# A decoder layer's self-attention: fourfold masked q, mask and softmax out of PSUM, float32 probabilities times values

## The chip, the cores and the metric

The kernel runs on one core of one Trainium2 chip. The metric is the device time of one execution in microseconds (us). The engines are named as in the profile: PE (TensorE, with PEld for its weight loads), DVE (VectorE), ACT (ScalarE), POOL (GpSimd), SP (SyncE).

## The reference

One pre-norm decoder layer over 32 sequences of 64 tokens, 512 features: self-attention, cross-attention to a context, and a gated feed-forward block, each added to the residual. Only the self-attention is touched by the change. It is this, with 32 query heads of 16 features, 8 key and value heads (four query heads share one), and within 64 tokens a causal mask:

```
x = x + attn(layernorm(x))
q, k, v = split(h @ w_qkv.T + b_qkv)          # 32 / 8 / 8 heads of 16
q, k = rope(q), rope(k)
scores = where(causal, q @ k.T / 16, finfo.min)
ctx = softmax(scores) @ v
out = ctx @ w_dense.T + b_dense
```

## The kernel before

All work before the cross-attention that matters here is in `self_attention`. The 2048 tokens go in four groups of 512 (eight sequences). Matmuls reach float32 precision by splitting: an operand is held as a high and a low half, and `split3` (L112 to 116) issues three matmuls: high by high, high by low, low by high.

For each group: layer norm (steps ln, lnT, ln_lo), one projection for v (v, v32, v_turn), and eight projections of 128 rows, alternately q and k for four pairs of key/value heads (proj). In a projection the two halves of the rotation lie on partitions 0 to 63 and 64 to 127. Per projection ACT copies the two halves swapped (L599, L600), DVE multiplies by cosine and sine (rope, L701, L703), POOL adds the two (L645), ACT writes the high half in half precision (L607) and POOL the low half (rope_lo, L652).

The attention of a group is 16 units; a unit is one pair of key/value heads' one member, and half of the group's tokens: 512 columns of 64-key score rows on 128 partitions (two query heads by 64 queries). A projection's 128 rows hold eight query heads, so for each head a copy of q is made in which the other heads' rows are zero: `mask_heads` multiplies by a column of 0 and 1, four instructions for the high half on DVE (L708) and four for the low half on ACT (L611). The scores of a unit are then 24 matmuls of 64 columns over 128 rows into one PSUM bank (two banks, taken in turn). POOL fills a block with the lowest float (fill, L657), DVE copies the scores over it where the causal mask allows (L717) and takes the maximum (L720), POOL subtracts it (L663), ACT takes the exponential (L616). PE turns the block (turn, L532), ACT and DVE split the turned block into halves (L621, L724), and PE multiplies it by the values, 24 matmuls of 17 columns (pv; the seventeenth column, of ones, gives the sum), which DVE divides by (norm, L733, L739). Four times per group the result is turned (dense), split (L626, L747), multiplied by the output weights (y) and added to the residual (L752).

The order is written out by hand. A turn has 16 steps, numbered 5 to 20; in step s every engine goes through the same list of kinds, in this order: norm, turn (unit s-1), fill (s+1), split_pT and pv (s-2), softmax (s), v_turn, score (s+1), mask (s+2), rope_lo, v, v32, lnT, rope, dense, ln, ln_lo, y, proj. Units are counted modulo 16, and a turn works on the attention of one group and on the projections of the next: the layer norm in steps 5 to 9, v in 9, the eight projections in steps 10, 11, 11, 13, 14, 15, 17 and 18, their rope one step later; dense in 16 to 19, y in 17 to 20. Each engine goes through its list in order, and waits on semaphores. There is one turn ahead with projections only (the prologue), three turns in a loop, and one behind with attention only (the epilogue).

The cross-attention, which is not changed, has a product of a mask with the identity (L1239), exponentials of 64 columns with a bias (L1324) and a float32 product of probabilities and values (L1264).

Of the kernel before, what the change touches and what calls it, by code (L numbers as in the profile page):

```python
# [16 lines left out]
F32 = mybir.dt.float32  # L17
# [101 lines left out]
def build(nc, io, out):  # L119
# [3 lines left out]
    with outer:  # L123
# [45 lines left out]
        causal = at("causal", F0 + 0.5, [S], I32)  # L169
        bd_row = at("bd_row", F0 + 1.25, [D], F32)  # L170
# [8 lines left out]
        with ExitStack() as ctx:  # L179
# [84 lines left out]
            def _(v):  # L264
# [34 lines left out]
                nc.vector.tensor_copy(ident_b[:, :], ident[:, :])  # L299
                nc.vector.tensor_scalar(mask_b[:, :], mask_i[:, :], 0.0, FILL_X, ALU.is_equal, ALU.mult).then_inc(sind.sem, 1)  # L300
# [31 lines left out]
def self_attention(nc, at, io, m):  # L332
# [14 lines left out]
    r16 = {n: at(n, A0 + 4 * i, [4 * GT], F16) for i, n in enumerate(("qa_h", "qa_l", "ka_h", "ka_l"))}  # L347
# [5 lines left out]
    va_h = at("va_h", A1 + 8, [GROUP * G * VW], F16)  # L353
    va_l = at("va_l", A1 + 9.125, [GROUP * G * VW], F16)
# [5 lines left out]
    qm_h = at("qm_h", ER, [2 * 2048], F16)  # L360
    qm_l = at("qm_l", ER + 8, [2 * 2048], F16)

    pr = at("pr_a", ER + 16, [4 * 512], F32)
    pt_h = at("pta_h", ER + 24, [4 * 512], F16)
    pt_l = at("pta_l", ER + 28, [4 * 512], F16)

    with ExitStack() as ctx:
# [9 lines left out]
        s_vp, s_v32, s_vt, s_vh, s_vl = sig("a_v_psum", 1), sig("a_v", 1), sig("a_v_turned", 1), sig("a_v_hi", 1), sig("a_v_lo", 1)  # L377
        s_qp = sig("a_proj_psum", 8)
        s_sw, s_t1, s_t2, s_r = sig("a_swapped", 8), sig("a_cos_term", 8), sig("a_sin_term", 8), sig("a_roped", 8)
        s_rh, s_rl = sig("a_roped_hi", 8), sig("a_roped_lo", 8)  # L380
        s_qmh, s_qml = sig("a_q_masked_hi", 16), sig("a_q_masked_lo", 16)
        s_S = sig("a_scores_psum", 16)
        s_fill, s_pred, s_mx, s_sub = sig("a_filled", 16), sig("a_causal", 16), sig("a_max", 16), sig("a_less_max", 16)
        s_exp, s_T, s_ones = sig("a_exp", 16), sig("a_pT_psum", 16), sig("a_v_ones", 0)
        s_ph, s_pl, s_O = sig("a_pT_hi", 16), sig("a_pT_lo", 16), sig("a_o_psum", 16)
# [15 lines left out]
        for s in range(FIRST, FIRST + UNITS):  # L401
# [9 lines left out]
            unit("fill", -1)  # L411
            unit("split_pT", 2)
# [5 lines left out]
            unit("mask", -2)  # L418
# [19 lines left out]
        def readers(kind, n):  # L438
            return {"lnT": (s_xl, n), "v": (s_v32, n), "v_turn": (s_vl, n), "proj": (s_t1, n), "dense": (s_cl, n), "y": (s_xr, n)}[kind]
# [42 lines left out]
        def _(pe):  # L482
            start(pe, s_xp, s_vp, s_vt, s_qp, s_S, s_T, s_O, s_cp, s_Y)

            def step(i, kind, n, bank, use):
# [26 lines left out]
                if kind == "score":  # L512
                    j, u, g, ring = n // 4, n // 2 % 2, n % 2, n // 2 % 2
                    pe.wait_ge(s_qmh.sem, s_qmh.at(i, n))
                    pe.wait_ge(s_qml.sem, s_qml.at(i, n))
                    if n % 4 == 0:
                        pe.wait_ge(s_rl.sem, s_rl.at(i, 2 * j + 1))
                    pe.wait_ge(s_pred.sem, s_pred.back(i, n, 2))
                    for t in range(2):
                        for hp in range(2):  # L520
                            for b in range(2):
                                q = ring * 2048 + (t * 2 + b) * 512 + (4 * g + 2 * hp) * S
                                kk = j * GT + (2 * u + t) * P + b * S
                                last = split3(nc, psS[n % 2][:, COL(t, hp, b):COL(t, hp, b) + S],
                                              qm_h[:, q:q + P], qm_l[:, q:q + P],
                                              r16["ka_h"][:, kk:kk + S], r16["ka_l"][:, kk:kk + S], True, True)
                    last.then_inc(s_S.sem, 1)
                if kind == "turn":
                    pe.wait_ge(s_exp.sem, s_exp.at(i, n))
                    pe.wait_ge(s_pl.sem, s_pl.back(i, n, 2))  # L530
# [4 lines left out]
                if kind == "pv":  # L535
                    j, u, g = n // 4, n // 2 % 2, n % 2
                    pe.wait_ge(s_pl.sem, s_pl.at(i, n))
                    if n == 0:
                        pe.wait_ge(s_vl.sem, s_vl.at(i, 0))
# [3 lines left out]
                    for t in range(2):  # L543
                        for hp in range(2):
                            for b in range(2):
# [4 lines left out]
                                last = split3(nc, psO[b][:, o:o + VW], pt_h[rows, c:c + P], pt_l[rows, c:c + P],  # L550
                                              va_h[rows, vc:vc + VW], va_l[rows, vc:vc + VW], True, True)
# [19 lines left out]
        def mask_heads(engine_op, half, qm, n):  # L571

            j, u, g, ring = n // 4, n // 2 % 2, n % 2, n // 2 % 2
            src = r16[half][:, j * GT + u * 256:j * GT + (u + 1) * 256].rearrange("p (c q) -> p c q", q=S)
            dst = qm[:, ring * 2048:(ring + 1) * 2048].rearrange("p (c h q) -> p c h q", h=8, q=S)
            for h in range(4 * g, 4 * g + 4):
                last = engine_op(dst[:, :, h, :], src, m["hmask"][:, h:h + 1])
            return last

        @block.scalar  # L580
        def _(act):
            start(act, s_xh, s_vh, s_sw, s_rh, s_exp, s_ph, s_ch, s_qml)

            def step(i, kind, n, bank, use):
# [5 lines left out]
                if kind == "v_turn":  # L590
                    act.wait_ge(s_vt.sem, s_vt.at(i, 0))
                    act.wait_ge(s_O.sem, s_O.at(i, -1))
                    act.wait_ge(s_ones.sem, s_ones.at(0, 1))
                    nc.scalar.activation(features(va_h), turned(bank[use]), ACT.Copy).then_inc(s_vh.sem, 1)
                if kind == "proj":
# [3 lines left out]
                    nc.scalar.activation(sw[0:64, o:o + GT], bank[use][64:128, :], ACT.Copy)  # L599
                    nc.scalar.activation(sw[64:128, o:o + GT], bank[use][0:64, :], ACT.Copy).then_inc(s_sw.sem, 1)  # L600
                if kind == "rope":
                    o, j = (n % 2) * GT, n // 2
                    dst = r16["qa_h" if n % 2 == 0 else "ka_h"]
                    act.wait_ge(s_r.sem, s_r.at(i, n))
                    act.wait_ge(s_S.sem, s_S.at(i - 1, 4 * j + 3))
                    act.wait_ge(s_qmh.sem, s_qmh.at(i - 1, 4 * j + 3))
# [1172 lines left out]
```

## Time and profile before

| | |
|---|---|
| median of 3 runs | 2124.65 us (2119.97 to 2127.39) |
| the profiled execution | 2124.25 us, its span 2122.5 us |
| busy over the span | PE 86%, DVE 68%, ACT 54%, POOL 32% |
| mean granted TensorE clock | 0.922 |

A busy share is an average over stages; the self-attention lies between about 54 and 545 us of the span (three loop turns between 117 and 472.9). Matmuls are pipelined and their ends are modelled, so starts are better to read than durations. A timeline's row gives the start, how long the merged instructions took, the engine, the line, the operation, out<-in by the program's names, sizes, and the count, and in brackets the engine's idle time just before.

### The profile page before, as it was taken

To read this page: it belongs to the slowest core of one execution; us is meant where nothing else is said; L and a number is where in the kernel's file an instruction comes from. 1 tells how busy PE (TensorE), PEld (TensorE's weight loads), DVE (VectorE), ACT (ScalarE), POOL (GpSimd) and SP (SyncE) were. 2 spreads that over 40 slices of the span, in tenths; PEclk is the share of its full clock that TensorE was granted. 3 is DMA by queue.
4 is the path that set the end of the run, shared out by engine and by line. 5 is a ranking of instruction groups with operands and counts; after the bars stand their busy time and mean duration, and the time that the engine had idled before them with its cause. 6 is when DMAs were issued, how large, how long until landed. Compare 5 with 4: busy or idle time off the path is not lost. (4 is left out here: it accounts for less than half of the span.)

```text
span 2122.5 us, 36664 instructions
## 1 busy us (share of the span) xinstructions
PE 1833.2 (86%) x12128; PEld 1372.0 (65%) x12128; DVE 1435.3 (68%) x2299; ACT 1135.7 (54%) x2779; POOL 688.5 (32%) x606
## 2 busy tenths in 40 slices
PE   3767676866799959999999999999999968999998
PEld 2556565655677747777777777777777744555555
DVE  6698887968544555556656566665566657878776
ACT  2556464645444436555556555565555536666664
POOL 0444343432022212222222222222222204666665
PEclk9768787875899979999999999999999979999999
DMA  6000000000432221111102011110110021111102
GB/s 201 1 2 1 2 1 1 2 1 2 139 116 105 89 87 40 31 40 40 40 10 62 17 44 35 40 40 30 40 40 20 11 80 31 41 50 40 40 0 80
DMA packets 80907, 89.56 MB, mean 42 GB/s; under 512 B 10800, under 2 KB 55984, under 8 KB 80688
## 3 DMA queue, kind: packets, MB, share of 16 engines
q1 hardware_dynamic: 75824, 86.85, 12.8%
q10 hardware_dynamic: 4992, 1.49, 0.3%
q8 instruction: 58, 0.95, 0.2%
q14 instruction: 33, 0.27, 0.0%
HBM read 67.34 MB, written 20.97 MB: 42 GB/s over the span
## 5 line engine op out<-in xcount | busy, mean ns | idle before, releaser
L1356 POOL TENSOR_TENSOR swx<-swx,sinx 128x512 f32<-128x512 f32 x128 | 165.7, 1295 | 276.2 <-ACT swx L1307 276.2
L114 PE MATMUL psX<-wo_h,ot_h 128*128 128x512 f32 x512 | 209.3, 409 | 38.1 <-DVE x_res L1417 38.1
L1324 ACT ACTIVATE pr_x<-psX,mx_x 128x64 f32<-128x64 f32 x512 | 152.7, 330 | 136.9 <-DVE mx_x L1397 136.6
L114 PE MATMUL psX<-xtx_h,wq_h 128*128 128x512 f32 x512 | 214.1, 418 | 3.9 <-issue 3.9
L1362 POOL TENSOR_TENSOR pr_x<-pr_x,rinv_x 128x512 f32<-128x512 f32 x64 | 66.9, 1046 | 455.8 <-DVE rinv_x L1403 455.8
L1315 ACT ACTIVATE q_h<-t1x 128x512 f16<-128x512 f32 x128 | 80.8, 631 | 238.0 <-DVE t1x L1385 238.0
L115 PE MATMUL psX<-xtx_l,wq_h 128*128 128x512 f32 x512 | 201.9, 394 | 0.0
L116 PE MATMUL psX<-xtx_h,wq_l 128*128 128x512 f32 x512 | 201.8, 394 | 0.0
L115 PE MATMUL psX<-wo_l,ot_h 128*128 128x512 f32 x512 | 200.3, 391 | 0.0
L116 PE MATMUL psX<-wo_h,ot_l 128*128 128x512 f32 x512 | 200.0, 391 | 0.0
L1591 PE MATMUL psF<-xtf_h,wgu 128*128 128x512 f16 x448 | 173.8, 388 | 7.2 <-issue 2.8
L1592 PE MATMUL psF<-xtf_l,wgu 128*128 128x512 f16 x448 | 172.8, 386 | 0.0
L1379 DVE TENSOR_TENSOR t1x<-psX,cosx 128x512 f32<-128x512 f32 x128 | 88.5, 692 | 104.3 <-ACT swx L1307 104.3
L708 DVE TENSOR_SCALAR qm_h<-qa_h,small 128x256 f16<-128x256 f16 x256 | 152.8, 711 | 0.0
L1391 DVE TENSOR_TENSOR q_l<-t1x,q_h 128x512 f16<-128x512 f32 x128 | 88.6, 693 | 89.3 <-ACT q_h L1315 89.3
L114 PEld LDWEIGHTS psX<-wo_h,ot_h 128*128 128x128 f32 x512 | 96.5, 188 | 78.6 <-DVE ot_l L1411 37.3
L1385 DVE TENSOR_TENSOR t1x<-t1x,swx 128x512 f32<-128x512 f32 x128 | 136.9, 1069 | 0.0
L1417 DVE TENSOR_TENSOR x_res<-psX,x_res 128x512 f32<-128x512 f32 x128 | 87.9, 686 | 66.9 <-PE psX L116 66.9
L663 POOL TENSOR_TENSOR pr_a<-pr_a,mx_a 128x512 f32<-128x512 f32 x64 | 66.8, 1044 | 200.0 <-DVE mx_a L720 200.0
L114 PEld LDWEIGHTS psX<-xtx_h,wq_h 128*128 128x128 f32 x512 | 97.5, 190 | 31.0 <-issue 14.5
L1324 ACT ACTIVATION_READ_ACCUMULATOR pr_x<-psX,mx_x 128x1 f32 x512 | 113.6, 222 | 0.0
L116 PEld LDWEIGHTS psX<-xtx_h,wq_l 128*128 128x128 f32 x512 | 97.1, 190 | 21.9
(201 smaller groups left out, 5248.1 us busy)
## 6 DMA issues: line engine op xcount, KB each, us to landing
v_scratch<-v_out SPq DMA_DIRECT2D x32, 256.0 KB, 2.2
k_scratch<-k_out SPq DMA_DIRECT2D x32, 256.0 KB, 2.5
stage_x<-in_wq SPq DMA_DIRECT2D x32, 256.0 KB, 2.7
k_x<-k_scratch SPq DMA_DIRECT2D x32, 256.0 KB, 3.3
v_x<-v_scratch SPq DMA_DIRECT2D x32, 256.0 KB, 3.4
stage_x<-in_wo SPq DMA_DIRECT2D x32, 256.0 KB, 2.8
x_res<-in_x SPq DMA_DIRECT2D x4, 1024.0 KB, 13.8
ctx_in<-in_ctx SPq DMA_DIRECT2D x16, 256.0 KB, 3.8
```

The lines of the kernel that those rows point to most:

```text
L114: nc.tensor.matmul(out, wh, xh, start=first, stop=False)
L115: nc.tensor.matmul(out, wh, xl, start=False, stop=False)
L116: return nc.tensor.matmul(out, wl, xh, start=False, stop=last)
L708: mask_heads(lambda dst, src, h: nc.vector.tensor_scalar(dst, src, h, None, ALU.mult), "qa_h", qm_h, n).then_inc(s_qmh.sem, 1)
L1324: last = nc.scalar.activation(pr[:, o:o + S], psS[n][:, c * S:(c + 1) * S], ACT.Exp, bias=mx[:, n * 8 + c:n * 8 + c + 1], accum_out=sums[: ...
L1356: nc.gpsimd.tensor_tensor(sw[:, o:o + GT], sw[:, o:o + GT], sinx[:, c:c + GT], ALU.mult).then_inc(s_t2.sem, 1)
L1379: nc.vector.tensor_tensor(t1[:, o:o + GT], psQ[n % 2][:, :], cosx[:, c:c + GT], ALU.mult).then_inc(s_t1.sem, 1)
L1385: nc.vector.tensor_tensor(t1[:, o:o + GT], t1[:, o:o + GT], sw[:, o:o + GT], ALU.add).then_inc(s_r.sem, 1)
L1391: nc.vector.tensor_tensor(lo, t1[:, o:o + GT].rearrange("p (c q) -> p c q", q=S), hi, ALU.subtract).then_inc(s_rl.sem, 1)
L1417: nc.vector.tensor_tensor(xr(y), psY[n % 2][:, :], xr(y), ALU.add).then_inc(s_xr.sem, 1)
L1591: nc.tensor.matmul(bank[:, :], w[:, wc:wc + P], xt_h[:, c:c + GT], start=True, stop=False)
L1592: nc.tensor.matmul(bank[:, :], w[:, wc:wc + P], xt_l[:, c:c + GT], start=False, stop=True).then_inc(s_z.sem, 1)
```

## The change

The partitions of q and k are laid out anew, so that the four query heads of one key/value head lie together on 64 partitions: within each 64, the first half of the rotation on 32 partitions and the second on the next 32. The swap of halves is then between neighbouring 32s, and is made by four copies instead of two. A masked q has room for four heads, not eight, and is kept for all four pairs; ACT writes the four masked high halves straight from the rotated q (with the scale 1/16 in the mask), and DVE writes the four low halves. `mask_heads`, the plain q halves and the step mask are gone. A unit's scores are on the 64 partitions of its key/value head.

The causal mask is added by a matmul ahead of the scores: identity times a row of 0 and a large negative number (`causal_b`, made once in the setup), into the same bank. Softmax reads PSUM: DVE takes the negated maximum; for even units ACT takes eight exponentials of 64 columns with the maximum as a bias; for odd units DVE adds the negated maximum into SBUF and ACT takes one exponential. POOL's fill and subtraction are gone. The turned probabilities and the values stay in float32, and the product is one plain float32 matmul in place of three; the splits (L724, L691) are gone.

```diff
 score:
-    pe.wait_ge(s_qmh.sem, s_qmh.at(i, n))
-    pe.wait_ge(s_qml.sem, s_qml.at(i, n))
-    pe.wait_ge(s_pred.sem, s_pred.back(i, n, 2))
+    rows = slice(g * 64, (g + 1) * 64)
+    if g == 0:
+        pe.wait_ge(s_exp.sem, s_exp.back(i, n, 2))
+    else:
+        pe.wait_ge(s_sub.sem, s_sub.back(i, n // 2, 1))
+    nc.tensor.matmul(psS[n % 2][:, :], m["ident_b"][:, :], cm, start=True, stop=False)
...
-    qm_h[:, q:q + P], qm_l[:, q:q + P], r16["ka_h"][:, kk:kk + S], r16["ka_l"][:, kk:kk + S], True, True)
+    qm_h[rows, q:q + P], qm_l[rows, q:q + P], ka_h[rows, kk:kk + S], ka_l[rows, kk:kk + S],
+    False, (t, hp, b) == (1, 1, 1))
 pv:
-    last = split3(nc, psO[b][:, o:o + VW], pt_h[rows, c:c + P], pt_l[rows, c:c + P],
-                  va_h[rows, vc:vc + VW], va_l[rows, vc:vc + VW], True, True)
+    last = nc.tensor.matmul(psO[b][:, o:o + VW], pt[rows, c:c + P], va[rows, vc:vc + VW],
+                            start=True, stop=True)
 ACT, proj:
-    nc.scalar.activation(sw[0:64, o:o + GT], bank[use][64:128, :], ACT.Copy)
-    nc.scalar.activation(sw[64:128, o:o + GT], bank[use][0:64, :], ACT.Copy).then_inc(s_sw.sem, 1)
+    for r in range(4):
+        last = nc.scalar.activation(sw[32 * r:32 * r + 32, o:o + GT],
+                                    bank[use][32 * (r ^ 1):32 * (r ^ 1) + 32, :], ACT.Copy)
 ACT, rope:
-    nc.scalar.activation(dst[:, j * GT:(j + 1) * GT], t1[:, o:o + GT], ACT.Copy).then_inc(s_rh.sem, 1)
+    if n % 2 == 0:
+        for h in range(HPG):
+            last = nc.scalar.activation(head(qm_h, j, h), batches(t1[:, o:o + GT]), ACT.Copy,
+                                        scale=m["hmask"][:, h:h + 1])
+    else:
+        nc.scalar.activation(ka_h[:, j * GT:(j + 1) * GT], t1[:, o:o + GT], ACT.Copy).then_inc(s_rh.sem, 1)
 ACT, softmax:
-    nc.scalar.activation(pr[:, o:o + 512], pr[:, o:o + 512], ACT.Exp, scale=SCALE_SELF).then_inc(s_exp.sem, 1)
+    if n % 2 == 0:
+        for c in range(8):
+            last = nc.scalar.activation(pr[:, o + c * S:o + (c + 1) * S], psS[0][:, c * S:(c + 1) * S],
+                                        ACT.Exp, bias=mx[:, k:k + 1])
+    else:
+        nc.scalar.activation(pr[:, o:o + 512], pr[:, o:o + 512], ACT.Exp).then_inc(s_exp.sem, 1)
 DVE, rope_lo of q:
+    for h in range(HPG):
+        last = nc.vector.scalar_tensor_tensor(head(qm_l, j, h), batches(t1[:, o:o + GT]),
+                                              m["hmask"][:, h:h + 1], head(qm_h, j, h), ALU.mult, ALU.subtract)
 DVE, softmax:
-    nc.vector.copy_predicated(v3, cm, psS[n % 2]...).then_inc(s_pred.sem, 1)
-    nc.vector.tensor_reduce(mx..., v3, AX_X, ALU.max).then_inc(s_mx.sem, 1)
+    nc.vector.tensor_reduce(top, p3, AX_X, ALU.max, negate=True).then_inc(s_mx.sem, 1)
+    if n % 2 == 1:
+        nc.vector.tensor_tensor(pr..., p3, top..., ALU.add).then_inc(s_sub.sem, 1)
```

## Rows read from the trace of the kernel before

**Rows 1.** Stretch, us, busy us (count) of PE, PEld, DVE, ACT, POOL; clock, DMA share, GB/s.
```profile
54.00:117.00 63.00, 44.01 (x364) 35.66 (x364) 42.91 (x72) 34.80 (x67) 33.57 (x33) 0.80 0.00 1
353.40:472.90 119.50, 84.98 (x1024) 69.57 (x1024) 99.61 (x184) 62.94 (x129) 48.20 (x52) 0.79 0.00 1
480.00:510.00 30.00, 21.04 (x366) 17.00 (x364) 29.66 (x63) 18.98 (x43) 11.24 (x16) 0.50 0.01 2
```
**Rows 2.** Groups of one loop turn (353.4 to 472.9): count, busy us, mean ns, idle before.
```profile
L708 DVE TENSOR_SCALAR qm_h<-qa_h,small 128x256 f16<-128x256 f16 x64 | 39.6, 722 | 0.0
L611 ACT ACTIVATE qm_l<-qa_l,small 128x256 f16<-128x256 f16 x64 | 27.0, 494 | 0.0
L663 POOL TENSOR_TENSOR pr_a<-pr_a,mx_a 128x512 f32<-128x512 f32 x16 | 16.7, 1044 | 56.6 <-DVE mx_a L720 56.6
...
L717 DVE COPY_PREDICATED pr_a<-causal,psA 128x512 f32<-128x512 int32 x16 | 11.7, 731 | 0.0
L724 DVE TENSOR_TENSOR pta_l<-psA,pta_h 128x512 f16<-128x512 f32 x17 | 11.5, 679 | 0.4 <-ACT pta_h L621 0.4
...
L621 ACT ACTIVATE pta_h<-psA 128x512 f16<-128x512 f32 x16 | 9.5, 592 | 8.7 <-PE psA L532 8.6
...
L599 ACT ACTIVATE swa<-psA 64x512 f32<-64x512 f32 x8 | 4.8, 594 | 12.4 <-PE psA L116 12.3
```
**Rows 3.** Waits of 100 to 510: who waited for whom, us, times, longest.
```profile
PE psA L114 <- DVE pta_l L724: 61.0, 34, 4.9
```
**Rows 4.** PE timeline: the transposes of unit 4 in two turns.
```profile
351.66 0.60 PE L532 MATMUL psA<-ident,pr_a 128*128 128x128 f32 x4
...
471.09 0.60 PE L532 MATMUL psA<-ident,pr_a 128*128 128x128 f32 x4
```
**Rows 5.** DVE timeline of that turn: first and eighth rope.
```profile
394.63 0.75 DVE L701 SCALAR_TENSOR_TENSOR t1a<-psA,small,cos_a 128x512 f32<-128x512 f32 x1 [1.02 <-ACT swa L600]
...
456.94 0.74 DVE L701 SCALAR_TENSOR_TENSOR t1a<-psA,small,cos_a 128x512 f32<-128x512 f32 x1
```
**Rows 6.** The cross-attention's line L1324: ns min/median/max, first and last start.
```profile
L1324 ACT ACTIVATE pr_x<-psX,mx_x x512: 305/327/405, 799.8 to 1706.2; 128x64 f32<-128x64 f32 x171
```
**Rows 7.** PE timeline: scores and values at both clocks, a transpose's duration.
```profile
269.69 0.19 PE L114 MATMUL psA<-va_h,pta_h 64*128 64x17 f16 x2
...
270.08 0.20 PE L114 MATMUL psA<-ka_h,qm_h 128*128 128x64 f16 x1
...
270.80 0.47 PE L114 MATMUL psA<-xta_h,wqk_h 128*128 128x512 f32 x1
...
281.21 0.27 PE L532 MATMUL psA<-ident,pr_a 128*128 128x128 f32 x1
...
286.41 0.24 PE L114 MATMUL psA<-ka_h,qm_h 128*128 128x64 f16 x1
...
287.37 0.78 PE L114 MATMUL psA<-xta_h,wqk_h 128*128 128x512 f32 x1
```
**Rows 8.** Cross-attention: mask product, float32 loads (ns min/median/max), a timeline row; a group's row.
```profile
L1239 PE MATMUL psX<-mask_b,ident_b x64: 389/390/615, 797.1 to 1701.7; 128*128 128x512 bf16 x64
...
L1264 PEld LDWEIGHTS psX<-pt_x,v_x x512: 182/187/333, 807.6 to 1712.4; 64*128 64x128 f32 x171
...
1302.27 1.14 PE L1264 MATMUL psX<-pt_x,v_x 64*128 64x256 f32 x8
...
L114 PEld LDWEIGHTS psA<-va_h,pta_h 64*128 64x128 f16 x512 | 21.6, 96 | 80.6 <-DVE pta_l L724 64.7 <-DVE ona L739 12.1 <-issue 3.9
```
**Rows 9.** DVE timeline of the prologue: first and sixth rope.
```profile
71.88 0.75 DVE L701 SCALAR_TENSOR_TENSOR t1a<-psA,small,cos_a 128x512 f32<-128x512 f32 x1 [3.43 <-ACT swa L600]
...
93.80 0.74 DVE L701 SCALAR_TENSOR_TENSOR t1a<-psA,small,cos_a 128x512 f32<-128x512 f32 x1
```
**Rows 10.** DVE timeline of the epilogue: the splits of two units, two apart.
```profile
485.93 0.68 DVE L724 TENSOR_TENSOR pta_l<-psA,pta_h 128x512 f16<-128x512 f32 x1
...
494.40 0.68 DVE L724 TENSOR_TENSOR pta_l<-psA,pta_h 128x512 f16<-128x512 f32 x1
```

More of the change, by code:

```diff
@@ L529, in step @@
                     pe.wait_ge(s_exp.sem, s_exp.at(i, n))
-                    pe.wait_ge(s_pl.sem, s_pl.back(i, n, 2))
+                    pe.wait_ge(s_pt.sem, s_pt.back(i, n, 2))
                     for c in range(4):
@@ L569, in _, with head, batches @@
             program(pe, step)
[L571 to L578, printed above, removed]
+        def head(qm, j, h):
+            return qm[:, j * 2048:(j + 1) * 2048].rearrange("p (c h q) -> p c h q", h=HPG, q=S)[:, :, h, :]
+        def batches(ap):
+            return ap.rearrange("p (c q) -> p c q", q=S)
         @block.scalar
         def _(act):
-            start(act, s_xh, s_vh, s_sw, s_rh, s_exp, s_ph, s_ch, s_qml)
+            start(act, s_xh, s_va, s_sw, s_rh, s_exp, s_pt, s_ch)
             def step(i, kind, n, bank, use):
@@ L592, in step @@
                     act.wait_ge(s_O.sem, s_O.at(i, -1))
-                    act.wait_ge(s_ones.sem, s_ones.at(0, 1))
-                    nc.scalar.activation(features(va_h), turned(bank[use]), ACT.Copy).then_inc(s_vh.sem, 1)
+                    act.wait_ge(s_ones.sem, s_ones.at(0, 0))
+                    nc.scalar.activation(features(va), turned(bank[use]), ACT.Copy).then_inc(s_va.sem, 1)
                 if kind == "proj":
@@ L601, in step @@
                 if kind == "rope":
                     o, j = (n % 2) * GT, n // 2
[L603 removed]
                     act.wait_ge(s_r.sem, s_r.at(i, n))
                     act.wait_ge(s_S.sem, s_S.at(i - 1, 4 * j + 3))
[L606 to L612 removed]
+                    if n % 2 == 0:
+                        for h in range(HPG):
+                            last = nc.scalar.activation(head(qm_h, j, h), batches(t1[:, o:o + GT]), ACT.Copy,
+                                                        scale=m["hmask"][:, h:h + 1])
+                        last.then_inc(s_rh.sem, 1)
+                    else:
+                        nc.scalar.activation(ka_h[:, j * GT:(j + 1) * GT], t1[:, o:o + GT], ACT.Copy).then_inc(s_rh.sem, 1)
@@ L704, in step @@
                                                    ALU.add, ALU.mult).then_inc(s_t2.sem, 1)
-                if kind == "mask":
-                    v.wait_ge(s_rl.sem, s_rl.at(i, n // 4 * 2))
-                    v.wait_ge(s_S.sem, s_S.back(i, n, 4))
-                    mask_heads(lambda dst, src, h: nc.vector.tensor_scalar(dst, src, h, None, ALU.mult), "qa_h", qm_h, n
-                               ).then_inc(s_qmh.sem, 1)
+                if kind == "rope_lo" and n % 2 == 0:
+                    o, j = (n % 2) * GT, n // 2
+                    v.wait_ge(s_rh.sem, s_rh.at(i, n))
+                    for h in range(HPG):
+                        last = nc.vector.scalar_tensor_tensor(head(qm_l, j, h), batches(t1[:, o:o + GT]),
+                                                              m["hmask"][:, h:h + 1], head(qm_h, j, h),
+                                                              ALU.mult, ALU.subtract)
+                    last.then_inc(s_ql.sem, 1)
@@ L1731 @@
     p = np.arange(P)
-    half, head, d8 = p // 64, p % 64 // 8, p % 8
+    half, head, d8 = p % 64 // 32, p // 64 * 4 + p % 32 // 8, p % 8
     g = lambda j: 2 * j + head // HPG
@@ L1740 @@
                              for gh in range(2) for par in range(2)])
-    swap = (p + 64) % P
+    swap = p ^ 32
     b = a["L0_attn_b_qkv"]
     bq, bk = b[q_rows].reshape(4, P).T, b[k_rows].reshape(4, P).T
-    hmask = (head[:, None] == np.arange(8)[None, :]).astype(np.float32)
+    hmask = (head[:, None] % 4 == np.arange(8)[None, :]).astype(np.float32) * np.float32(SCALE_SELF)
     iota = (p[:, None] + P * np.arange(4)[None, :]).astype(np.float32)
```

114 lines of the change are left out of this document (45 added, 69 removed).

## The prediction

> **What bounds the kernel now.** I read the page's busy shares first, then the busy times by stretch, the instruction groups of one turn, and last the timelines of single engines. Only the self-attention stage is touched; the stages behind it start after it, so what it gains or loses reaches the end in full. The stage is five parts: a prologue (54 to 117), three loop turns of some 119 us, and an epilogue (472.9 to 545) [rows 1]. In the third loop turn VectorE (DVE) is busy 99.6 of 119.5 us, TensorE (PE) 85.0 at a mean granted clock of 0.79, ScalarE (ACT) 62.9, GpSimd (POOL) 48.2. In the epilogue's middle (480 to 510) DVE is busy 29.66 of 30 us: there it is the bound, with PE at 0.50 of its clock.
>
> The groups of one turn [rows 2] say on what: 64 mask products (L708) 39.6 us, 16 masked copies out of PSUM (L717) 11.7, 17 splits of the turned probabilities (L724) 11.5. L708 has a mean of 722 ns, but the four of one step take 1.68 to 4.2 us in the DVE timeline. POOL waits 56.6 us of the turn for the maximum, and the waits of the stage [rows 3] show PE waiting 61.0 us for the split. So a unit goes from engine to engine, and DVE is late at most hops.
>
> Where in a turn? PE's transposes of unit 4 mark its start, 351.66 and 471.09 [rows 4], 119.4 us apart. The first rope of the next group starts on DVE at 394.63 and the eighth at 456.94 [rows 5]. So a turn is three stretches: A, 43.0 us of units with little else (steps 5 to 10); B, 62.3 us in which the eight q and k projections are rotated; C, 14.1 us to the next turn.
>
> **The change part by part.** *DVE, per turn.* Gone are L708 39.6, L717 11.7, L724 10.9 (16 at 0.68) and the split of v, 0.7: 62.9 us. New are eight subtractions of the maximum out of PSUM (about 0.69, as L724) 5.5, and four low halves of the masked q, four instructions each, at the 0.66 at which ropes of this size follow one another: 10.6. DVE falls to about 99.6 - 62.9 + 16.1 = 53 us and is no longer the bound.
>
> *ACT, per turn.* Gone are the 64 low masks L611, 27.0. New: the swap of the rotated halves becomes four copies of 32 partitions instead of two of 64. A copy of 512 columns costs 594 ns on 64 partitions (L599) and 592 on 128 (L621) [rows 2], so partitions don't count and 1.2 becomes 2.4 per projection, 8 times: +9.5 (0 if half the partitions were half the time, which these two rows speak against). The high q becomes four masked copies instead of one, each as a copy of 512 columns before (0.59, L621, 0.55 apart): 2.2 instead of 0.55, four times: +6.6. Eight of the sixteen exponentials become eight of 64 columns with their own bias. The nearest row is the cross-attention's L1324, 0.327 for the instruction alone [rows 6]; overlapped I take 0.25, bounds 0.2 and 0.33: 2.0 for eight, against 0.63: +11. ACT stays at 63 - 27 + 27 = 63 us, but these now stand on the rope's chain.
>
> *POOL.* Sixteen subtractions (16.7), the fills and the low halves of q go, and with them two hops per unit; the rope's addition stays.
>
> *PE, per unit.* The scores keep 24 matmuls of 64 columns on 64 rows: 18 took 0.96 at the half clock (286.41 to 287.37), 24 took 0.72 at the full one (270.08 to 270.80) [rows 7]; I expect no change, since neither the columns nor the count change. The mask product, 512 columns, is a row that the cross-attention has (L1239, 0.390 with its drain; 0.22 apart): +0.22, or 0.43 at half clock. The probabilities times values were 24 half-precision matmuls in 0.39 (269.69 to 270.08), the two row halves side by side. They become eight float32 matmuls, and the trace shows that one of those is issued as two passes: L1264 has 512 for 256 in the program, eight last 1.14 us with 256 columns each [rows 8]. With 17 columns a pass should cost its weight load. Four float32 transposes take 0.60 [rows 4], the last 0.27 of it [rows 7], so they are 0.11 apart: 8 passes per half, halves side by side, 0.9 us; all 16 in line 1.8. I take 0.9, since the halves ran side by side in both kinds of row; at half clock about double. A unit on PE is then transposes 0.6, values 0.9, mask 0.22, scores 0.72, small gaps 0.25: 2.7 us at the full clock (before: 2.0), 4.7 at half.
>
> The half-precision load of 64x128 lasts 96 ns in the trace and the float32 one 187 [rows 8]: by durations twice as much. The Trainium skill, "TensorE: Matmul & The Clock Gate", Weight-path perf modes, says that the fast weight load is only for types other than float32 and reads four blocks of columns at once. By the durations sixteen loads would take about 16/24 x 2 x 0.39 = 0.5 us, by the rule four times the rate, about 1.0; the 0.11 above agrees with the rule, and over 64 units the two differ by some 30 us of PE. The sum below goes by the 0.11.
>
> *Waits.* A score's PSUM bank was free once DVE had copied it; now it is held until the exponentials two units before have read it (even units) or the subtraction has (odd). PE waits there in order, and behind the scores stand the dense product, the projection and, next step, the transposes. The bank of an even unit comes free 0.55 + 2.0 after ACT turns to it, in the step ahead of the one that needs it, so by the step lengths below the scores don't wait. On DVE the low half of q waits for ACT's four masked copies; behind it stands the next rope, and that is counted in B.
>
> *Stretch A after.* An odd unit's step is bound by PE, 2.7. An even unit's by ACT: copy of the turned block 0.55, eight exponentials 2.0, and 0.85 until the transposes are back, 3.4. Three pairs 18.3; four layer-norm transposes 2.2; the v and the first projection 2 x 2.73 (twelve matmuls, 0.23 apart), less 1.4 beside exponentials, 4.1; the first swap 2.5. That is 27 at the full clock; at half clock everywhere 6 x 4.7 + 4.4 + 10.2 + 2.5 = 45. PE is nearly gapless in it, and I allow 4 us at the half clock: 31. Gain 43 - 31 = 12.
>
> *Stretch B after.* The chain of one projection: swap (ACT) 2.4, rope (DVE) 1.4, addition (POOL) 1.3, high half (ACT) 0.55 for k, 2.2 for q, four hops 0.3. From rope to rope: first to second 7.8; third 2.2 (a swap only); fourth 10.6 (an even unit's copy and exponentials 2.6, PE 5.5, swap 2.5); fifth 6.0; sixth 8.4 (q's high half, and its low half ahead on DVE); seventh 15.5 (addition, copies, maximum, exponential and v 7.6, dense product and projection 5.5, swap 2.4); eighth 11.8. Sum 62.3: what DVE's masks gave up, the longer copies take. With 3 for the half clock after PE's idle times, a loss of 3. The bounds: -8 if the clock holds and exponentials take 0.2, +9 at 0.33 and the half clock.
>
> *Stretch C after.* The dense product no longer waits behind the split: 0.75 + 2.75 + 2.7 + 2.75 + 2.3 for the half clock = 11.3 against 14.1. Gain 2.8.
>
> *Prologue.* The same chains without units to overlap with: the first six ropes lie between 71.88 and 93.80 [rows 9], 21.9 us, with nothing of DVE's masks in the way. Each swap adds 1.2 (six, with the one ahead of the first rope), each of the three q's high halves up to 1.65, and 1.2 of it is hidden: +11.
>
> *Epilogue.* Two units take 8.47 us (485.93 to 494.40) [rows 10]; after, 3.4 + 2.7 and a hop, 6.2, at the full clock, 9.4 at half. Five pairs: 11 saved or 5 lost; I take 8 saved, as the waits of [rows 3] that broke PE's work there are gone.
>
> Sum: 3 x (12 - 3 + 2.8) = 35 gained in the loop, 11 lost ahead, 8 gained behind: -32. The profiled execution took 2124.25 (span 2122.5), a hair from the median 2124.65, so 2124.25 - 32 = 2092 us. The setup's one new mask row of 64 columns is under 0.3 us.
>
> For q's masked copies, the Trainium skill, "ScalarE: Activation LUTs", What ACT_TABLE_LOAD costs, adds about 93 ns for a scale read from memory; no 512-column row here has one. By it the twelve copies on loop chains that I count would cost 3 x 4 x 4 x 0.09 = 4.5 us more, 2096.
>
> **The rivals.**
> 1. *PE keeps its clock, ACT's chain shrinks.* For it: in the windows of [rows 1] PE falls to 0.79 because it waits for DVE, and those waits go. Against: stretch B leaves PE idle behind ACT's exponentials. Then A gives 16, B 8, C 5, three times 29, the epilogue 11, the prologue still costs 11: 2037.
> 2. *PE becomes the bound at the half clock.* Place: the float32 weight loads and the mask product in every unit of A and of the epilogue; it decides once a unit on PE lasts longer than the present 4.24 us, that is at the half clock (4.7). For it: the epilogue ran at 0.50 with PE busy 21.04 of 30 us. Then A loses 2, B 9, C gives 0, three times 11; epilogue 5, prologue 11: 2124 + 49 = 2173.
> 3. *It comes to nothing.* A gains 7, B loses 5, C gives 1: 9 in the loop, and the prologue takes it: 2124 within 6.
> That the masks might not leave the path is not open: L708 and L611 are gone from the program.
>
> **How the numbers follow.** A measurement of this kernel can tell about 0.3%, 6.4 us, from no change. Forecast (2092, its own range 2070 to 2115) 0.5; rival 1 0.2; rival 2 0.18; rival 3 0.12. Faster: 0.5 + 0.2 = 0.70; same 0.12; slower 0.18. The range 2045 to 2140 leaves out the end of rival 1 and most of rival 2, about 2 in 10.
>
> **What would show it.** DVE at about 53 us per turn; a turn of 107 to 109 us, stretch A near 31, B near 65, with ACT's swaps and masked copies ahead of each rope; the first six ropes 31 to 33 us apart. Per unit the float32 values 0.9 at the full clock. A clock near 1.0 in A says rival 1, 0.5 with PE gapless rival 2. The forecast is wrong if the 64-column exponentials follow at over 0.33, or if the float32 halves don't run side by side.

## The result and the profile after

The changed kernel takes 2147.18 us (median of four runs, 2139.08 to 2162.58), the kernel before 2124.93: a ratio of 1.0117, 95% interval 1.0093 to 1.014. The change made the kernel slower, by about 22 us; the prediction was 2092, 32 us faster. The profiled execution of the changed kernel is its fastest run, 2139.08 us with a span of 2137.3, 14.8 more than before.

The page of the changed kernel, its busy line and its clock line:

```profile
PE 1910.5 (89%) x11680; PEld 1430.0 (67%) x11680; DVE 1268.0 (59%) x2008; ACT 1135.8 (53%) x2859; POOL 573.9 (27%) x461
...
PEclk8777887875799989999999999999999979999999
```

DVE fell from 68 to 59%, as meant. The self-attention is in slices 2 to 11 of the clock line: the granted clock is at 0.7 to 0.8 in most of them, and at 0.5 in the epilogue's.

The last residual (DVE's x_res) starts at 555.1 for 539.5; behind it the span is 1582.2 us for 1583.0. So the whole difference of these two executions is in the stage. By the starts of the ropes and residuals (a turn ends here with a residual, in the prediction with the transposes of unit 4, which come 0.3 us earlier):

| us | before | after | change | predicted |
|---|---|---|---|---|
| eighth rope of the prologue | 110.0 | 125.7 | 15.7 lost | 11 lost |
| stretch A, turns 1 (from that rope), 2, 3 | 47.0, 42.6, 42.6 | 38.2, 29.5, 29.5 | 35.0 gained | 36 gained |
| stretch B, three turns | 61.4, 62.3, 62.3 | 71.2 each | 27.5 lost | 9 lost |
| stretch C, three turns | 14.3 to 14.5 | 15.4 each | 2.9 lost | 8.4 gained |
| epilogue behind C | 68.1 | 72.6 | 4.5 lost | 8 gained |

The third turn and the epilogue's middle of the changed kernel, by stretch (busy us and count of PE, PEld, DVE, ACT, POOL; then granted clock, DMA share, GB/s), answering to [rows 1]:

```profile
366.30:395.99 29.69, 28.06 (x357) 23.27 (x355) 15.83 (x34) 14.93 (x42) 5.06 (x4) 0.94 0.01 2
395.99:467.14 71.15, 59.47 (x482) 47.63 (x481) 35.56 (x65) 43.80 (x96) 12.40 (x10) 0.81 0.00 1
467.14:482.50 15.36, 12.60 (x87) 9.94 (x84) 4.66 (x10) 4.57 (x13) 2.44 (x2) 0.78 0.00 1
...
493.98:522.80 28.82, 28.82 (x271) 23.45 (x272) 8.53 (x21) 10.04 (x33) 0.00 (x0) 0.50 0.01 2
```

In the epilogue PE is now busy 28.82 of 28.82 us at 0.50 of its clock: there it is the bound, where DVE was. In B no engine is full, and the clock is 0.81. The ropes of that turn on DVE (L693 answers to L701 of [rows 5]) show where B became long:

```profile
406.29 0.75 DVE L693 SCALAR_TENSOR_TENSOR t1a<-psA,small,cos_a 128x512 f32<-128x512 f32 x1 [0.76 <-ACT swa L600]
...
420.59 0.75 DVE L693 SCALAR_TENSOR_TENSOR t1a<-psA,small,cos_a 128x512 f32<-128x512 f32 x1 [4.80 <-ACT swa L600]
...
434.67 0.75 DVE L693 SCALAR_TENSOR_TENSOR t1a<-psA,small,cos_a 128x512 f32<-128x512 f32 x1
453.57 0.75 DVE L693 SCALAR_TENSOR_TENSOR t1a<-psA,small,cos_a 128x512 f32<-128x512 f32 x1 [2.20 <-ACT swa L600]
467.14 0.75 DVE L693 SCALAR_TENSOR_TENSOR t1a<-psA,small,cos_a 128x512 f32<-128x512 f32 x1 [1.55 <-ACT swa L600]
```

Third to fourth 14.3 us (10.6 predicted), sixth to seventh 18.9 (15.5), seventh to eighth 13.6 (11.8); the other four are within 0.4 of the prediction. In the PE timeline of the fourth interval, first a unit that follows a projection without a wait, then the unit ahead of the fourth rope (the idle time ahead of it in brackets), the first product of its projection, and the transposes behind that:

```profile
401.53 0.60 PE L534 MATMUL psA<-ident,pr_a 128*128 128x128 f32 x4
402.06 1.07 PE L552 MATMUL psA<-v_a,pt_a 64*128 64x17 f32 x16
403.06 0.39 PE L519 MATMUL psA<-causal_b,ident_b 128*128 128x512 bf16 x1
...
408.57 1.11 PE L534 MATMUL psA<-ident,pr_a 128*128 128x128 f32 x4 [4.32 <-ACT pr_a L621]
409.61 1.90 PE L552 MATMUL psA<-v_a,pt_a 64*128 64x17 f32 x16
...
413.37 0.79 PE L114 MATMUL psA<-xta_h,wqk_h 128*128 128x512 f32 x1
...
417.97 0.60 PE L534 MATMUL psA<-ident,pr_a 128*128 128x128 f32 x4
```

The clock falls to 0.50 (1.2 GHz) during the wait of 4.32 us for ACT's eight exponentials and stays there until 417.2, and the unit with its projection takes 9.4 us (408.57 to 417.97) where the full clock would take some 5.5, the figure of the prediction. The values take 1.00 us per unit at the full clock (402.06 to 403.06) and 1.83 at half, the mask product 0.32 and 0.54: PE's work was sized about right, its clock was not.

In stretch C PE has a wait as well, at the values of unit 2, for the division of the unit pair before (DVE's ona):

```profile
474.15 1.07 PE L552 MATMUL psA<-v_a,pt_a 64*128 64x17 f32 x16 [2.76 <-DVE ona L731]
```

Behind it the clock is at 0.50 from 475.2 to 482.0, and the dense product takes 5.1 us (477.07 to 482.21) for the 2.8 of the one before the wait.

### The profile page after: what moved, and what is told of

It is laid out like the page before. It is cut to its first block and busy times, and to the rows that moved or that the text cites. A ratio compares the mean times of both kernels' runs of the same rounds, so it can differ in the third digit from the quotient of the medians.

```text
span 2137.3 us, 35075 instructions
## 1 busy us (share of the span) xinstructions
PE 1910.5 (89%) x11680; PEld 1430.0 (67%) x11680; DVE 1268.0 (59%) x2008; ACT 1135.8 (53%) x2859; POOL 573.9 (27%) x461
## 5 line engine op out<-in xcount | busy, mean ns | idle before, releaser
L114 PEld LDWEIGHTS psX<-xtx_h,wq_h 128*128 128x128 f32 x512 | 97.5, 190 | 30.9 <-issue 14.5
L654 POOL TENSOR_TENSOR t1a<-t1a,swa 128x512 f32<-128x512 f32 x32 | 40.9, 1279 | 280.0 <-DVE swa L695 280.0
L600 ACT ACTIVATE swa<-psA 32x512 f32<-32x512 f32 x128 | 75.2, 588 | 76.2 <-PE psA L116 74.7
## 6 DMA issues: line engine op xcount, KB each, us to landing
x_res<-in_x SPq DMA_DIRECT2D x4, 1024.0 KB, 13.6
```

The source lines that it names most:

```text
L114: nc.tensor.matmul(out, wh, xh, start=first, stop=False)
```

## The experiments

Three theories stood at the start. C: the clock after PE's waits is the loss. A: ACT's longer chain is. F: the float32 product makes PE the bound. The unread products that several runs add are this function of PE's, called ahead of its wait with a free bank; nothing that is computed changes (in the run on the kernel before, the row is one of `mask_b`):

```
def keep_busy(dst, count):
    row = m["causal_b"][:, :].rearrange("p (c k) -> p c k", c=1).to_broadcast([P, 8, S])
    for _ in range(count):
        nc.tensor.matmul(dst[:, :], m["ident_b"][:, :], row, start=True, stop=True)
```

**The swap in two copies.**

```diff
-for r in range(4):
-    last = nc.scalar.activation(sw[32 * r:32 * r + 32, o:o + GT],
-                                bank[use][32 * (r ^ 1):32 * (r ^ 1) + 32, :], ACT.Copy)
+for r in range(2):
+    last = nc.scalar.activation(sw[64 * r:64 * r + 64, o:o + GT],
+                                bank[use][64 * (r ^ 1):64 * (r ^ 1) + 64, :], ACT.Copy)
```

> The changed kernel (2147 us) with the swap of the rotated halves made by two copies of 64 partitions again (the halves then pair the wrong rows of the new layout, so this part of the computation is changed; the work is otherwise the same). Three theories. (C) Clock: after each long wait PE runs at the half clock (0.50), and the doubled projection, dense product and unit behind the wait are the loss. (A) ACT's chain: the longer swap, the masked copies and the 64-column exponentials on the way from rope to rope are the loss by themselves. (F) PE is the bound through the float32 product (1.00 us per unit at full clock, 1.83 at half) and the mask product. A says 1.2 us off each of 31 projections: 37 us, 2110, and the intervals at half clock keep their PE part. C says the same 37, and some 5 to 10 more where the shorter waits keep the clock: 2100 to 2105. F says under 10: 2137 or more.

Measured 2143.73 us (ratio 1.0081, 1.0053 to 1.011): 3.5 less than the changed kernel, with intervals that overlap: a miss for A and C alike, and by the time alone what F expected. Against F speaks the trace. The stretches A and B of its third turn, the columns as above:

```profile
354.90:392.10 37.20, 35.62 (x330) 29.34 (x327) 16.12 (x35) 14.02 (x40) 5.06 (x4) 0.68 0.01 1
392.10:454.90 62.80, 57.54 (x507) 45.88 (x506) 36.20 (x66) 36.63 (x83) 12.40 (x10) 0.86 0.00 1
```

B fell by 8.4 us, the 1.2 per projection that A and C expected, and A, in which only one swap takes part, grew by 7.7 at a clock of 0.68. What was left of the gain was lost behind the stage: 1599.3 us from the last residual to the end, for 1582.2. Two more places that take a gain back; both are followed up below.

**The values in half precision.**

```diff
-pt = at("pt_a", A0 + 8, [4 * 512], F32)
-va = at("v_a", A1 + 8, [GROUP * G * VW], F32)
+pt = at("pt_a", A0 + 8, [4 * 512], F16)
+va = at("v_a", A1 + 8, [GROUP * G * VW], F16)
```

> The changed kernel with the turned probabilities and the values in half precision, one pass and one fast load for each of the eight products of a unit (less precise). By 8 of the 24 products that took 0.39 us before [rows 7], a unit's values fall from 1.00 to 0.13 us at full clock, from 1.83 to 0.25 at half. F: most of the 64 units gain 0.9 to 1.6: some 75 us, 2070. C: the epilogue's eleven units at half clock gain 1.6 each, 17; stretch A 6 x 0.87 per turn, 16; of B and C some five units ahead of a projection, 15: together 48, 2099. A: only A and the epilogue, 33: 2114.

Measured 2102.49 us (0.989, 0.9852 to 0.9928), 45 less than the changed kernel: nearest to C's 48 (F expected 75, A 33). Between the two profiled executions it is 35: the epilogue gained 14.4, A 3.1 to 3.5 per turn, B 3, C 0.9. That B gains is C's; A's theory had nothing there.

**Unread products in the loop**, ahead of units 12 and 0 and of the values of unit 2.

```diff
+pe.wait_ge(s_pt.sem, s_pt.back(i, n, 2))
+keep_busy(psP[n % 2], {12: 12, 0: 12}.get(n, 0))
 pe.wait_ge(s_exp.sem, s_exp.at(i, n))
-pe.wait_ge(s_pt.sem, s_pt.back(i, n, 2))
...
 pe.wait_ge(s_pt.sem, s_pt.at(i, n))
+keep_busy(psP[n % 2], {2: 8}.get(n, 0))
```

> The changed kernel, and PE issues products whose result nothing reads (the 512-column mask product into a free bank of PSUM, 0.21 us each at full clock) in its three longest waits of a turn: 12 ahead of the transposes of units 12 and 0, 8 ahead of the values of unit 2. More work for PE, none less. C: the granted clock stays at 1.0 behind these waits; the fourth interval of B falls from 14.3 to about 10.6, the seventh from 18.9 to about 15.5, C from 15.2 to about 12.5, together 10 per turn: 2147 - 30 = 2117 (2105 to 2127). A: the waits are ACT's, nothing is gained: 2147 to 2152. F: PE is the bound and gets 32 x 0.21 to 0.43 us more per turn: 2167 to 2188.

Measured 2138.64 us (1.0061, 1.0034 to 1.0088), 8.5 less, where theory C had expected 30 and theory A nothing. The C stretches fell to 12.2 and B to 65.6 to 68.8, nearly as theory C had it; but A took 38.4 us in the second and third turn of the profiled execution, for 29.5, which returned 18.

**Unread products in the epilogue** (8 ahead of unit 5, 3 ahead of units 6 to 15, by the same call).

> The changed kernel with such unread products in the epilogue alone: 8 ahead of the transposes of unit 5, 3 ahead of each of units 6 to 15. C: the clock is kept at 1.0 from the first units on, a pair of units falls from 9.61 us to 6.5 to 7, five pairs gain 13 to 15: 2132. If the half clock stays all the same, each unit has 1.3 us more on PE: 2147 + 16 = 2163, which F expects as well. A: ACT's chain of 3.4 + 2.7 us sets the pair, so the time would not rise: 2147.

Measured 2132.97 us (1.0035, 1.0011 to 1.0059), 14 less, as C had it. Two stretches A of one execution, the second turn's and the third's, and the epilogue's middle:

```profile
250.40:288.80 38.40, 36.79 (x355) 30.38 (x353) 16.15 (x34) 15.11 (x42) 5.07 (x4) 0.69 0.00 1
375.40:404.80 29.40, 27.81 (x355) 23.01 (x353) 15.83 (x34) 14.92 (x41) 5.08 (x4) 0.94 0.01 2
...
497.00:525.00 28.00, 28.00 (x405) 21.50 (x404) 12.07 (x30) 14.42 (x46) 0.00 (x0) 1.00 0.01 2
```

The same instructions of one loop take 38.4 us at a clock of 0.69 and 29.4 at 0.94, in one execution. PE is busy some 95% of the time at either level, so it is not idle time that separates them. In the epilogue the clock is at 1.00 with 405 matmuls in 28 us, where the changed kernel had 271 in 28.8: more work, done sooner. From this the two-level theory L.

**Unread products everywhere**: those of both runs above, and 5 and 2 ahead of units 5 and 6 in the loop; together 39 per loop turn (the expectation counts 25).

> The changed kernel with unread products of 512 columns in every place where the clock fell: those of the loop run (12 ahead of the transposes of units 12 and 0, 8 ahead of the values of unit 2) and of the epilogue run (8, then 3 per unit), and 5 and 2 ahead of units 5 and 6 in the loop. Theory L, two levels: stretch A is one sequence that PE runs without gaps at either level, 29.5 us where the clock stays near 1.0 and 38.4 where it falls at the first units (both lengths were seen in the turns of one execution), and the epilogue likewise. L expects A at 29.5 to 31 in every turn, B 65.6 to 69, C 12.2, the end 16 shorter: 2139 - 3 x (3.2 + 2.4) - 16 = 2105. Rival W: the useless work costs as much as the clock gives (25 products more per loop turn, 5 us): 2125 or more.

Measured 2095.65 us (0.9858, 0.9812 to 0.9905): 52 less than the changed kernel, 1.4% under the one before, with everything computed as in the change. Stretches A, B, C of the third turn and the epilogue's middle; and PE's way through the fourth interval:

```profile
351.04:380.02 28.98, 28.14 (x363) 22.77 (x363) 15.82 (x34) 14.85 (x42) 5.07 (x4) 1.00 0.01 2
380.02:444.29 64.27, 56.38 (x509) 43.09 (x508) 35.55 (x65) 43.75 (x95) 12.44 (x10) 0.97 0.00 1
444.29:456.47 12.18, 11.15 (x88) 8.26 (x85) 4.65 (x10) 4.58 (x13) 2.44 (x2) 1.00 0.01 1
462.00:490.00 28.00, 28.00 (x415) 21.29 (x414) 11.50 (x29) 14.87 (x52) 0.00 (x0) 1.00 0.01 2
```
```profile
388.22 2.76 PE L484 MATMUL psA<-causal_b,ident_b 128*128 128x512 bf16 x12
392.62 0.66 PE L540 MATMUL psA<-ident,pr_a 128*128 128x128 f32 x4 [1.64 <-ACT pr_a L628]
...
395.33 0.50 PE L114 MATMUL psA<-xta_h,wqk_h 128*128 128x512 f32 x1
...
398.20 0.60 PE L540 MATMUL psA<-ident,pr_a 128*128 128x128 f32 x4
```

The wait for ACT is still there (twelve unread products and 1.64 us), and unit and projection behind it take 5.6 us (392.62 to 398.20) for 9.4. Theory L stands, and the clock alone made the changed kernel slower than the one before: only work was added here. Between the profiled executions B gained 20.6 us in three turns, C 9.5 and the epilogue 16.0. A gained nothing: in the first turn, where its clock is still at 0.80, it takes 41.3 us for 38.2.

**The same with the swap in two copies.**

> The run before it with the swap made by two copies of 64 partitions (the halves pair the wrong rows of the layout; the work is otherwise the same). Without the unread products this edit shortened B by 8.4 us per turn and A grew by 7.7. L: that was the clock of A, so here the 8.4 of B stay gained, and 3.6 ahead of the loop: 3 x 8.4 + 3.6 = 29 less than the run before it, about 2076. Rival O: A's growth comes from the shorter chain itself (units arrive later, PE waits for ACT): the gain is given back here too, 0 to 5 less, about 2102.

Measured 2091.51 us (0.983, 0.9798 to 0.9862), 4 less than with four copies. Inside the stage the last residual comes at 492.0 for 513.1, 21 sooner, but only in part as L had it. A in the second and third turn stays at 28.3 and 28.4 with the clock at 1.00, so its growth without the unread products was the clock, and O is out. B falls to 61.5 for 64.3, so of the 8.4 per turn only 2.8 stay. Without the unread products the shorter waits had also raised B's clock, from 0.81 to 0.86, which is held here already; how the rest divides is not shown (the fifth interval grew by 1.4). The other 13 of the 21 are 8.0 in the first turn's A (its clock at 0.95 for 0.80) and 4.9 ahead of the loop. Behind the stage the gain is gone: 1599.5 us to the end for 1579.7. Two turns of the cross-attention there, then ACT's timeline at its wait, and the queue of instruction loads (packets, MB) of the whole execution:

```profile
970.00:1208.70 238.70, 224.41 (x1362) 173.52 (x1361) 141.14 (x209) 131.49 (x418) 57.69 (x48) 0.99 0.12 35
```
```profile
1112.21 0.63 ACT L1283 ACTIVATE wo_h<-stage_x 128x512 fp32r<-128x512 f32 x1 [1.19 <-issue]
```
```profile
q14 instruction: 60, 0.49, 0.1%
```

In the run with four copies the same work (417 ACT instructions, 1360 matmuls) fits in 232.0 us. ACT stands 1.19 us for nothing that the profile names, about a third of the 3.3 us that a turn loses, and the queue has 60 packets for 30 in the changed kernel.

**The same with 32 copies of one column behind ACT's last step of the stage**, which put back the 32 instructions that the shorter swap took out.

```diff
 program(act, step)
+for c in range(32):
+    nc.scalar.activation(sw[0:32, c:c + 1], m["hmask"][0:32, 0:1], ACT.Copy)
```

> The run with unread products everywhere and the swap by two copies left the self-attention 21 us sooner than the one with four (last residual 492.0 against 513.1), and lost 20 of them in the stages behind, which nobody edited: the cross-attention took 119.4 us per loop turn for 116.2, with ACT idle 1.2 us at its copy of a weight for no reason that the profile names, and the queue of instruction loads had 60 packets for 30. Both kernels that were slow there had 32 ACT instructions fewer ahead of the cross-attention. Here 32 copies of one column follow ACT's last step of the self-attention, and nothing else changes. Theory I (where ACT's code lies decides whether its loop is loaded again in each turn): 30 packets again, 116.2 per turn, 2091.5 - 20 + 1 = 2073. Rival R (the stages behind are slower because the self-attention ended at another moment, by clock or by transfers): no change, 2088 to 2095.

Measured 2072.51 us (0.9763, 0.9738 to 0.9788), as theory I had it, with the two turns of the cross-attention in 232.0 us:

```profile
970.00:1202.00 232.00, 221.23 (x1360) 171.22 (x1360) 141.97 (x208) 131.10 (x416) 57.62 (x48) 1.00 0.12 36
```
```profile
q14 instruction: 30, 0.25, 0.0%
```

More ACT instructions, 19 us less. The 32 copies run from 487.8 to 490.8, before the last residual and while ACT has nothing else to do, so they delay nothing: where ACT's code lies decides. From the first exponential of the cross-attention to the last it is 906 us here and with four copies, and 922 to 924 in the three kernels with 32 ACT instructions less; whether the code is the cause in the other two as well was not tested. (This layout needs four copies, so the time is a measurement and no version to use.)

**Half precision with unread products.** The edit of the half-precision run on the kernel with unread products everywhere.

> The run before those with the probabilities and the values in half precision, one pass (less precise). Without the unread products this edit gained 45 us, of it 14 in the epilogue. L: most of that was PE at the half clock; at the held clock A gains 3 per turn, B and C 1 to 2, and the epilogue, bound by ACT's chain of 3.4 + 2.7 per pair, nothing: 10 to 18 less, 2105 - 14 = 2091. F (the float32 product is a cost of its own): the 45 again, 2060.

Measured 2079.81 us (0.9774, 0.9738 to 0.981), 16 less than with float32, as L had it, where the edit gained 45 without the unread products. How much of the 45 was clock is not shown exactly: the clock was not held in B here (0.87 in the third turn), and B took 65.9 to 67.9 us for 64.3, 8 us in three turns given back.

**The swap shared by ACT and DVE.**

```diff
 ACT, proj:
-for r in range(4):
+for r in range(2):
 DVE, rope, ahead of the rotation:
+v.wait_ge(s_qp.sem, s_qp.at(i, n))
+v.wait_ge(s_r.sem, s_r.back(i, n, 2))
+for r in (2, 3):
+    last = nc.vector.tensor_copy(sw[32 * r:32 * r + 32, o:o + GT],
+                                 bank["proj", n, 1][32 * (r ^ 1):32 * (r ^ 1) + 32, :])
```

> The run with unread products everywhere, and the swap shared: ACT copies two blocks of 32 partitions, DVE the other two at the same time, then the rope (everything is computed). DVE has 1.3 us more per projection, in which it waited for ACT anyway. L: each rope comes 1.1 us sooner, as in the run with two copies: 31 x 1.1 = 34 less at most, and A keeps its clock: 2075 to 2080. O: the gain is given back in A: 2100. If the two engines' copies hinder each other at the bank, 2105.

Measured 2141.95 us (1.0052, 1.0008 to 1.0096), 46 more: a miss. DVE in the third turn:

```profile
407.62 2.74 DVE L715 SCALAR_TENSOR_TENSOR qm_l<-t1a,small,qm_h 128x512 f16<-128x512 f32 x4 [2.78 <-ACT qm_h L616]
410.39 1.40 DVE L702 COPY swa<-psA 32x512 f32<-32x512 f32 x2
411.89 0.75 DVE L707 SCALAR_TENSOR_TENSOR t1a<-psA,small,cos_a 128x512 f32<-128x512 f32 x1
```

DVE's copies stand in its list behind its low halves of q, so they came after ACT's (from 407.61) and not beside them; whether two engines' copies hinder each other was not measured. Rope to rope 9.8 us for 8.1, B 71.3 for 64.3. Between the profiled executions 28 us are lost inside the stage and 23 behind it. It too has 32 ACT instructions less in its code, 70 packets in that queue, and 1602.6 us behind the stage.

**Every unit by the subtraction.**

```diff
 ACT, softmax:
-if n % 2 == 0:
-    for c in range(8):
-        last = nc.scalar.activation(..., psS[0][:, c * S:(c + 1) * S], ACT.Exp, bias=mx[:, k:k + 1])
-else:
+if True:
 DVE, softmax:
-if n % 2 == 1:
+if True:
```

> The run with unread products everywhere, and every unit takes the odd units' way: DVE adds the negated maximum into SBUF, ACT takes one exponential of 512 columns (0.62) instead of eight of 64 (1.75), everything is computed. Theory A (ACT's eight exponentials are on the rope's chain in B): four even units of B gain 1.1 less 0.7 for the subtraction each, 0.4 x 4 x 3 = 5, and C and the epilogue's pair (3.4 + 2.7) up to 1 each per even unit: 2095 - 8 = 2087. Rival: PE is the bound at the held clock (2.7 per unit) and nothing changes, 2095; it has 7 x 16 ACT instructions less, and if its code falls as in the runs with 32 less, 2107 to 2115 with 60 packets of instruction loads.

Measured 2105.06 us (0.9898, 0.9872 to 0.9923), 9 more than with the eight exponentials, with intervals that overlap, and neither A's 2087 nor the rival's 2095. Behind the stage nothing is lost (1579.6 us, 39 packets), so the rival on ACT's code is out. B takes 65.8, the first A 49.4 for 41.3 and the second 34.1 for 29.5, with the clock at 0.50 in places where it had been held. Whether that is the subtraction's hop or only unread products at the wrong places is not settled.

**The kernel before with unread products**, five ahead of the scores of each unit but the first two.

```diff
+keep_busy(psP[(n + 1) % 2], 5)
 pe.wait_ge(s_qmh.sem, s_qmh.at(i, n))
 pe.wait_ge(s_qml.sem, s_qml.at(i, n))
```

> The kernel before, with five unread products of 512 columns ahead of the scores of each unit. Theory D: before, DVE bounds most of a turn and PE's level matters only where PE alone stands ahead of a projection (fourth interval 12.0, seventh 18.6, eighth 11.5, stretch C): 2 to 4 us per turn, nothing in the epilogue, where DVE had no idle time: 2112 to 2122. Rival U (the held clock is worth the same in any kernel, the 44 us that it gave the changed one): 2080. If the products come in the way of the scores: 2125 to 2140.

Measured 2123.44 us (0.9983, 0.9966 to 1.0001): no difference shown, just over D's range and far from U's 2080. Third turn and epilogue:

```profile
352.10:470.20 118.10, 95.69 (x1108) 69.87 (x1108) 99.09 (x183) 62.91 (x129) 48.23 (x52) 0.88 0.01 1
481.00:510.00 29.00, 20.77 (x399) 14.10 (x393) 28.62 (x64) 18.57 (x42) 10.54 (x14) 1.00 0.01 2
```

The epilogue's clock is 1.00 for 0.50, and DVE is as busy as before (28.62 of 29 us): where DVE bounds, PE's level is worth nothing. It became worth something through the change.

**More unread products in the half-precision kernel**: 18 for 12 ahead of units 12 and 0.

> The run with half-precision values and unread products (2080) still had the clock at 0.50 for some 7 us behind the transposes of unit 12 and of unit 0 in each loop turn. Here 18 products instead of 12 stand ahead of each of the two. L: B falls from 67 to about 64 per turn, 3 x 3 = 9: 2071. Rival W: 18 products last 3.8 us at full clock and 7.7 at half, as long as the wait or longer, and delay the unit: 2080 to 2090.

Measured 2076.23 us (0.9772, 0.9756 to 0.9788); the interval overlaps that of the run with 12, and B is at 65.6 to 67.8 for the 64 that L expected: no gain shown, and neither expectation met.

## Why the prediction was wrong

The step that failed is the clock of PE, in three terms of the sum, and in one of them a wait beside it. Between the profiled executions the sum is off by 48 us: B 18.5, epilogue 12.5, C 11.3, prologue 4.7, A 1.

- *Stretch B*, "With 3 for the half clock after PE's idle times, a loss of 3": the loss was 8.9 to 9.8 per turn. The chain itself was right: with the clock held but for 3.4 us in the eighth interval, B is 64.3 for the 62.3 of the sum without half clock, and third to fourth rope 10.5 for 10.6, sixth to seventh 15.4 for 15.5. At the half clock behind each long wait the fourth interval alone is 3.7 longer.
- *Stretch C*, "2.3 for the half clock": 15.4 for 11.3 (15.1 by the prediction's marker), 12.2 with the clock held, so the half clock costs 3.2. The larger part of this miss is a wait: without the 2.3 the sum is 9.0, and it puts at nothing the 2.76 us in which PE waits for DVE's division (L731); with the clock held they are still there, as eight unread products and 0.92 us. Waits for that division stood in [rows 8], 12.1 us in all (L739).
- *Epilogue*, "6.2, at the full clock, 9.4 at half ... I take 8 saved, as the waits of [rows 3] that broke PE's work there are gone": a pair of units took 9.61, gapless at 0.50. Without waits the clock did not come back until 540; with three more products per unit it did (6.63 per pair, the added work included).

With unread products everywhere the loop gained 32 (35 predicted), the epilogue 11.5 (8), the prologue lost 17.2 (11), and the run came to 2095.65 for the 2092 predicted. So the forecast was about that of a kernel whose clock is kept, though its sum had counted some half clock in each turn; that the totals come so close is in part luck. Of rival 2, which the range's upper end left out for the most part, three terms were measured about as it had them (B 9 lost, C 0 for 1 lost, epilogue 5 lost); only its A (2 lost) was wrong, since A kept most of the clock (0.78 in the first turn, 0.94 in the others).

*Stretch A*, 31 predicted, 29.5 measured in two turns of the profiled execution, was right by luck: I allowed 4 us of half clock as an average, and in this run and the two with unread products in the loop or in the epilogue the second and third A are 29.5 or 38.4. The other runs of the changed kernel, 7 to 9 us and more above the profiled one, fit one slow A or more; their traces were not taken.

*Prologue*: the first six ropes lie 32.5 us apart (31 to 33 predicted). I stopped there; the seventh and eighth intervals grew by 2.7 and 2.3 more, and 15.7 is the sum for 11.

*What was right:* DVE no longer the bound; swap 2.38 for 2.4; masked q 2.46 for 2.2; eight exponentials 1.57 from the first to the next instruction for 2.0. A unit on PE at the full clock takes 2.71 (2.7), at half 4.8 (4.7). The values at 1.00 agree with the sum made with four times the rate, and not with the one by load durations (0.5). The Trainium skill, "TensorE: Matmul & The Clock Gate", Weight-path perf modes, gives the four as theory for fp8 alone, and about two as measured. The rows here lie above two: a float32 pass takes 0.063 us (16 in 1.00), a half-precision one 0.016 in the kernel before (24 in 0.39) and 0.025 in the half-precision run (eight in 0.20), factors of 3.9 and 2.5. The scale read from memory lengthens one masked copy to 710 ns from 641 for the plain copy of k, but in a row of four they follow one another at 0.62 us, the swap's copies at 0.60. Of the 93 ns per copy that the Trainium skill, "ScalarE: Activation LUTs", What ACT_TABLE_LOAD costs, gives for it, nearly nothing reached the path.

*"What it gains or loses reaches the end in full"* held for the change itself, and fell for three of the experiments, which lost 17 to 23 us behind the stage; for one of them the padded run shows that it is where ACT's code came to lie, for the other two the packets of the instruction queue speak for it.

## What to carry to other kernels

Where a change takes the bounding engine out of the way and PE becomes the next, price each stretch at both clock levels, with every wait of PE's that the trace before shows in it, and forecast one of the two, not a mean between them. A gain in a chain can be taken back by the clock of the stretch behind it, so an edit is best measured where the clock is held, and a few unread products in PE's waits can hold it. When a stage that nobody edited gets slower, look at the queue of instruction loads before looking for a mechanism in the kernel.

## What the runs showed of the hardware that was not expected

- PE at the half clock, busy 51.1 of 51.3 us, stayed there in the epilogue from 488.9 to 540; the same units with three 512-column products each ran at 1.00, in 6.63 us per pair for 9.61.
- One stretch of a loop took 38.4 and 29.4 us in two turns of one execution, at granted clocks of 0.69 and 0.94, with PE busy at 95% in both.
- Where the code of ACT's loop lies is worth 19 us: 32 instructions of one column each, ahead of a loop that they don't belong to, brought two of its turns from 238.7 to 232.0 us and the instruction queue from 60 packets to 30. The Trainium skill, "Runtime: NRT & Kernel Launch", Instruction fetch mechanics, says that a taken branch whose target isn't in the two blocks held must load it before execution goes on. The packets and ACT's 1.19 us of unnamed idle time agree; which block it is no run here shows.
